# Edge products of a graph layer: fixed ranges of 22 destinations instead of register addresses, separate PSUM banks, no zero products between them

**Trace summary.** How to read it: one execution, slowest core, us unless ns; L and a number is a source line. 1 busy time by engine, 2 the same in 40 slices (tenths; PEclk the granted TensorE clock), 3 DMA queues, 4 the chain that set the end, 5 groups by cost and what they waited for, 6 DMA issues and landing times.

```text
span 382.5 us, 9568 instructions
## 1 busy us (share of the span) xinstructions
PE 342.8 (90%) x2756; PEld 251.0 (66%) x2763; DVE 234.0 (61%) x659; ACT 150.4 (39%) x469; POOL 130.0 (34%) x244
## 2 busy tenths in 40 slices
PE   0599999999899999999999999999999999999910
PEld 0457788999688788885745566656666665567800
DVE  0646638940343325076698877779879998468540
ACT  1235546410121504112814366544556665444600
POOL 8200000500000000052580255456656666455536
PEclk9999999999999999998999999999999999999975
DMA  7941104940299930000042679999999999999006
GB/s 216 250 114 47 41 4 121 210 115 7 72 395 383 386 142 0 0 2 0 0 177 100 222 259 388 385 387 386 382 356 390 385 385 386 388 384 335 3 1 67
DMA packets 52456, 79.11 MB, mean 207 GB/s; under 512 B 3307, under 2 KB 19895, under 8 KB 52408
## 3 DMA queue, kind: packets, MB, share of 16 engines
q1 hardware_dynamic: 50458, 76.81, 57.9%
q0 software_dynamic: 720, 0.64, 1.5%
q10 hardware_dynamic: 1230, 1.05, 1.0%
HBM read 77.21 MB, written 1.30 MB: 205 GB/s over the span
## 4 chain that ended last, share of the span: by engine, by line
PE 85%; DVE 4%; DMA 3%; issue 2%; POOL 2%; ACT 1%; SPq 1%; POOLq 1%; DVEq 0%; ACTq 0%
PE ps L1289 83%; PE ps L1292 3%; DMA reg<-in_L_gnn_Wc_dram 3%; POOL out_dram L594 1%; DVE reg L1282 1%; DVE cols L1151 0%; POOLq L105 0%; DVE reg L1145 0%; SPq L399 0%; DVE colp L1157 0%; ACT reg L623 0%; ACT reg_w L632 0%; POOL reg_w L583 0%; DVE acc L973 0%; DVE rank L1142 0%
## 5 line engine op out<-in xcount | busy, mean ns | idle before, releaser
L1289 PE MATMUL ps<-reg 128*64 128x256 f32 (+6 forms) x1397 | 237.8, 310 | 2.7 <-issue 1.0
L1289 PEld LDWEIGHTS ps<-reg 128*64 128x64 f32 (+5 forms) x1399 | 164.0, 143 | 17.2 <-issue 4.5
L1289 PE MATMUL ps<-reg,reg_w 128*64 (+1 forms) x688 | 155.2, 384 | 1.4 <-issue 1.0
L1289 PEld LDWEIGHTS ps<-reg,reg_w 128*64 128x64 f32 (+1 forms) x688 | 94.0, 139 | 50.7 <-issue 6.5
L583 POOL TENSOR_TENSOR reg_w<-reg_w 128x128 f32 x150 | 76.7, 511 | 77.8 <-ACT reg_w L814 58.9
L1237 DVE SCALAR_TENSOR_TENSOR reg_w<-reg_w,nid,reg 128x128 f32 x167 | 62.2, 376 | 24.2 <-PE ps L1289 18.5
L813 ACT COPY reg_w<-ps 64x128 f32<-64x128 f32 x150 | 39.4, 263 | 62.2 <-PE ps L1289 61.6
L1237 DVE SCALAR_TENSOR_TENSOR reg<-reg_w,reg 128x128 f32 x150 | 60.9, 406 | 0.4 <-issue 0.4
L1289 PE MATMUL ps<-zeros_b 128*128 128x256 bf16 (+2 forms) x226 | 53.8, 307 | 1.3 <-ACT reg L701 0.9
L814 ACT COPY reg_w<-ps 64x128 f32<-64x128 f32 x150 | 39.2, 261 | 3.6
L1289 PEld LDWEIGHTS ps<-zeros_b 128*128 128x128 bf16 x231 | 22.4, 98 | 8.3 <-issue 2.6
(11 more groups left out here) (254 smaller groups left out, 294.3 us busy)
## 6 DMA issues: line engine op xcount, KB each, us to landing
reg<-in_L_ffn_w2s_dram SPq DMA_DIRECT2D x127, 512.0 KB, 11.4
reg<-in_edge_attr_dram SPq DMA_DIRECT2D x13, 336.0 KB
reg<-in_L_gnn_Wc_dram SPq DMA_DIRECT2D x3, 512.0 KB, 8.8
reg<-in_L_gnn_Wn_dram SPq DMA_DIRECT2D x3, 256.0 KB, 5.3
reg<-in_x_dram ACTq DMA_DIRECT2D x1, 512.0 KB
out_dram<-acc SPq DMA_DIRECT2D x1, 512.0 KB
reg<-in_edge_attr_dram SPq DMA_DIRECT2D x13, 39.0 KB
reg<-in_L_mix_w_qkv_dram ACTq DMA_DIRECT2D x1, 384.0 KB, 7.2
```

The lines of the kernel that those rows point to most:

```text
L1289: return e.matmul(to, lhsT, rhs, start=start, stop=stop, skip_group_check=True)
```

**Timings so far.**

- median of 3 runs: 382.61 us (382.58 to 383.47)
- the profiled execution: 384.48 us, of which 382.5 us lie in the recorded span
- TensorE (PE) busy: 342.8 us, 90%
- TensorE's weight loads (PEld): 251.0 us, 66%
- VectorE (DVE) busy: 234.0 us, 61%
- ScalarE (ACT) busy: 150.4 us, 39%
- GpSimd (POOL) busy: 130.0 us, 34%
- share of the last chain on TensorE: 85%

**Computes.**

```
hn  = h @ Wn + bn                       # 625 x 256
et  = e @ We + be                       # 20625 edges, 64 features each
m   = hn[src] + et
agg = segment_sum(m, dst) / count(dst)
h   = relu(layernorm(concat(hn, agg) @ Wc + bc))     # three layers
```

**Patch.** The register addresses go. Each block gets a range of 22 destinations (`WX`) whose first column follows from its number alone (`first_column`), so every address is known when the kernel is built. Where a range crosses a bank's border the product is cut in two (`pieces`). A bank of AT now holds 102 whole destinations without overlap, and ET's two parts meet without one. The zero product between the two edge products is gone, and so are the table `tab_e`, the additions of heads and tails, and the waits that went with them. `jhot` and `dhot` are twice as wide (110 and 22 columns), and the ring holds 6 groups instead of 7, so that group 6's masks now come after the steps on `acc`. VectorE's steps on the indices are rewritten about `first_column`; the flag also covers destinations below the range.

```diff
-HR = 7
+HR = 6
-IDLE = 256
-WX = 11
+WX = 22
 JX = WX * NT
-BD = 92
+BD = 512 // NT
+STEP_E = round(EB * N / ((NB - 0.5) * EB) * 2 ** 13)
+SHIFT_E = 16
+BASE_E = STEP_E // 2 - (WX - 1) * 2 ** 12 + SHIFT_E * 2 ** 13
+
+def first_column(b):
+    return max(0, min(N - WX, (b * STEP_E + BASE_E >> 13) - SHIFT_E))
+
+def pieces(c0, c1, step):
+    cuts = [c0] + [c for c in range(step, N, step) if c0 < c < c1] + [c1]
+    return list(zip(cuts[:-1], cuts[1:]))
...
-            e.wait_ge(E_tail, 1)
-            e.copy(heads, ps[:, 1:7, 0:(WX - 1) * NT].rearrange("p b (d t) -> p b d t", t=NT)).then_inc(heads_ready, 1)
...
-            c(e.tensor_copy(tab_row[:, :, :].rearrange("p f g -> p (f g)"), ps[0:1, 3, 0:2 * NB]))
-            c.wait()
-            c(e.tensor_copy(tab_e[:, :], tab_row[:, 0, :]))
-            c(e.tensor_reduce(out=anyf[:, :], in_=tab_row[:, 1, :], axis=AX.X, op=ALU.max))
+            c(e.tensor_reduce(out=anyf[:, :], in_=ps[0:1, 3, 0:NB], axis=AX.X, op=ALU.max))
...
             for g in range(NG):
+                e.wait_ge(hots, g + 1)
+                e.wait_ge(er_ready, g + 1)
                 for b in blocks(g):
-                    if b % RU == 0:
-                        at = registers(tab_e[0:1, b:min(b + RU, NB)], mybir.EngineType.PE, TOP_E)
-                    at_w, at_e = within(at[b % RU] & 4095, E_TAIL - JX), within(at[b % RU] >> 12, 4096 - WX)
-                    if b == g * EG:
-                        e.wait_ge(hots, g + 1)
-                        e.wait_ge(er_ready, g + 1)
+                    c0, s = first_column(b), b % (HR * EG)
                     for q in range(2 if b < NB - 1 else 1):
-                        s = b % (HR * EG)
-                        mm(ps_flat[:, bass.ds(at_w, JX)], bhot[:, s, :, q], jhot[:, s, :, q], False, False)
-
-                        mm(ps[:, 0, 0:IDLE], zeros_b[:, 0:128], zeros_b[:, 0:IDLE], False, False)
-                        ins = mm(ps_flat[0:EC, bass.ds(at_e, WX)], er[:, 2 * b + q, :], dhot[:, 2 * s + q, :], False, False)
+                        for d0, d1 in pieces(c0, c0 + WX, BD):
+                            o = d0 % BD * NT
+                            mm(ps[:, d0 // BD, o:o + (d1 - d0) * NT], bhot[:, s, :, q],
+                               jhot[:, s, (d0 - c0) * NT:(d1 - c0) * NT, q], False, False)
+                        for d0, d1 in pieces(c0, c0 + WX, 512):
+                            o = 7 * 512 + d0 if d0 < 512 else E_TAIL + d0 - 512
+                            ins = mm(ps_flat[0:EC, o:o + d1 - d0], er[:, 2 * b + q, :],
+                                     dhot[:, 2 * s + q, d0 - c0:d1 - c0], False, False)
                 ins.then_inc(edge_done, 1)
...
-            e.wait_ge(at_ready, AT_V["heads"])
+            e.wait_ge(at_ready, AT_V[0])
```

More of the change, by code:

```diff
@@ L152, in graph_layer @@
         mkvT = sb("mkvT", [MEM, 2, HID])
-        thr = sb("thr", [NB, 7])
+        w0_i = sb("w0_i", [NB, 2], I32)
+        w0 = sb("w0", [NB, 2])
         lim = sb("lim", [NB, 2])
[L155 to L159, removed]
+        tw = sb("tw", [NB, 3])
         tab_any = sb("tab_any", [1, 1], I32)
@@ L208, in graph_layer @@
         jhot = part16(reg, 10958, EP, BF16, HR * EG, JX, 2)
-        dhot = part(reg, 13310, EP, HR * EG * 2, WX)
+        dhot = part(reg, 10958 + HR * EG * JX, EP, HR * EG * 2, WX)
         raw = part(reg, 25768 + 5376, EP, ED, EG * 2 * DE)
@@ L235, in graph_layer @@
         key_o = part(reg_q, 2992, EP, NB, 2)
+        key_u = part(reg_q, 3158, EP, NB, 2)
         AT = part(reg_q, 0, 128, NT, R)
@@ L244, in graph_layer @@
         c_row = part(reg_q, 8320, 128, R)
-        heads = part(reg_w, 5120, 128, 6, WX - 1, NT)
         xf = part(reg_q, 0, 128, NT, D)
@@ L302, in graph_layer @@
         MADE = {n: i + 1 for i, n in enumerate((
-            "ident", "lhs", "e65", "ones", "thr", "iota", "iota2", "below", "row0", "kk", "ones_b", "zeros_b", "bd",
+            "ident", "lhs", "e65", "ones", "w0", "iota", "iota2", "below", "row0", "kk", "ones_b", "zeros_b", "bd",
             "er_ones", "ids", "row65"))}
@@ L318, in graph_layer @@
         edges_end, w_keys, w_hot, w_done = (sem(n) for n in ("edges_end", "w_keys", "w_hot", "w_done"))
-        E_main, E_tail, E_ready, heads_ready, p_c, c_ready, at_ready, at_ready_s, ET_ones, hc_ready = (sem(n) for n in (
-            "E_main", "E_tail", "E_ready", "heads_ready", "p_c", "c_ready", "at_ready", "at_ready_s", "ET_ones", "hc_ready"))
-        AT_V = {b: n + 1 for n, b in enumerate((0, "heads", 2, 4, 6))}
+        E_main, E_ready, p_c, c_ready, at_ready, at_ready_s, ET_ones, hc_ready = (sem(n) for n in (
+            "E_main", "E_ready", "p_c", "c_ready", "at_ready", "at_ready_s", "ET_ones", "hc_ready"))
+        AT_V = {b: n + 1 for n, b in enumerate((0, 2, 4, 6))}
         AT_S = {b: n + 1 for n, b in enumerate((1, 3, 5))}
@@ L386, in at_bank @@
         def at_bank(b):
-            d0, d1 = (b * BD + (WX - 1 if b else 0)), min((b + 1) * BD, N)
-            o = (d0 - b * BD) * NT
+            d0, d1 = b * BD, min((b + 1) * BD, N)
             return (AT[:, :, d0:d1].rearrange("p t d -> p d t"),
-                    ps[:, b, o:o + (d1 - d0) * NT].rearrange("p (d t) -> p d t", t=NT))
+                    ps[:, b, 0:(d1 - d0) * NT].rearrange("p (d t) -> p d t", t=NT))
         @block.sync
@@ L1000, in _ @@
                                          op0=ALU.add, op1=ALU.add))
+                w.wait()
+                w(e.tensor_tensor(key_o, key_o, key_u, ALU.add))
                 w.wait()
@@ L1369, in _ @@
                     tr(ps[0:EP, 2, (j * 2 + q) * NB:(j * 2 + q + 1) * NB], idxf[:, j, q::2], NB)
-            for r in range(2):
-                tr(ps[0:1, 3, r * NB:(r + 1) * NB], tl[:, r:r + 1], NB)
-            tr(ps[0:EP, 3, 2 * NB:3 * NB], tl[:, 2:3].broadcast_to([NB, EP]), NB).then_inc(p_idx, 1)
+            tr(ps[0:1, 3, 0:NB], tw[:, 2:3], NB)
+            tr(ps[0:EP, 3, 2 * NB:3 * NB], w0[:, 1:2].broadcast_to([NB, EP]), NB).then_inc(p_idx, 1)
             w12(0)
```

55 lines of the change are left out of this document (21 added, 34 removed).

**Estimate beforehand.** TensorE's pace in the edge stage was taken as the bound: 165 halves at 0.146 us plus 1.75 make 25.9 instead of 40.2 us; less 0.3 for waits, 14.0 off, from 382.61 to 368.6 us, range 366.6 to 373.6.

**Effect.** New time over old: 0.971, so faster.

The changed kernel took 374.39 us in the median of four runs (370.71 to 377.02), the kernel before 382.6 (382.46 to 383.47): a ratio of 0.971, 95% interval 0.966 to 0.975. It is faster, as forecast, but by 8.2 us in the medians where 14.0 were forecast. The median lies 5.8 us above the point given and 0.8 above the range's end of 373.6, and the four runs spread over 6.3 us where those of before spread over 1. That spread is the first thing to explain. (The ratio counts the two faster of the four runs, whose mean of 371.5 us is inside that range; the profiled execution is the slowest of the four.)

The account below looks back on a forecast made before the run.

Parts of the forecast that it names:

- A half bound by loads, 0.146 us: Edge stage on TensorE: weight loads of 0.058, 0.030 and 0.058 us set each half's time, 0.146 us in sum.
- The cuts, 1.75 us: Edge products cut at bank borders: 35 more bf16 and 6 more fp32 products add 1.75 us to the stage.
- Masks: VectorE's masks in the edge stage: a new group every 1.97 us, the last ready at 84.8 us.
- TensorE bounds by 0.6 us: End of the edge stage: TensorE alone gives 87.2 us, masks alone would allow 86.6.
- the sum's 0.3 us for such waits: Edge stage: 0.3 us taken off the 14.3 us gain for waits on masks, both engines being nearly level.
- Nothing gained or lost outside the stage: Before and after the edge stage: longer masks and dropped steps fall into idle or covered time, no gain counted.
- the clock falls: Rival, edge stage: without zeros TensorE's clock halves, 51.8 us for the stage, 394.2 us in all; chance 0.11.
- the part fall that the rival names: TensorE's clock at half for only part of the time: 373 to 382 us, included in the rival's chance of 0.11.
- the prediction's own signs of being wrong: Edge stage: clock showing 0.5, products 0.17 us apart, or TensorE idling for masks before group 9.
- every term doubles: Price of the clock rival: 51.8 us for the edge stage, 11.6 more than now, 394.2 us.
- Issue as the bound, or an exposed first load: Rival, edge stage: a half takes 0.17 us, stage 30.8, time 373.2 us; chance 0.13 for 371 to 374.
- The wide pass: Rival, edge stage: blocks do not fit their ranges of 22, so the wide pass runs; chance 0.01.

Follow-up runs that it names:

- e7: Changed kernel with 96 instead of 66 columns of weights in most fp32 edge products; 384.41 us, ratio 1.000.
- e9: Changed kernel with only the first 11 of each range's 22 destinations multiplied, at fixed addresses without zeros; 384.33 us, ratio 1.003.
- e1: Changed kernel with the product of 256 zero columns back between the two edge products of each half; 386.04 us, ratio 1.007.
- e6: Changed kernel without the cut of the fp32 product at column 512 (table partly wrong); 369.41 us, ratio 0.964.
- e2: Kernel before with only its zero products between the edge products taken out, register addresses kept; 386.34 us, ratio 1.008.
- e3: Changed kernel with 32 of the 66 feature columns as weights in the fp32 edge product; 417.24 us, ratio 1.088.
- e4: Changed kernel with a product of 128 zero columns between the edge products in groups 10 and 11 only; 369.21 us, ratio 0.963.
- e8: Changed kernel with one product of 256 zero columns in each of the six halves cut at column 512; 370.92 us, ratio 0.967.
- e10: Changed kernel with e8's edit, plus zero products after the attention block's one-column products and spread among products with one row of weights; 370.25 us.
- e0: Changed kernel run again with nothing edited; 373.67 us in the median of six.

**Why the prediction came out as it did.**

*A half bound by loads, 0.146 us.* Right: 0.146 in the changed kernel, and shown by e7 (longer loads, longer half) and e9 (half the stream, same half). The single starts of the loads show the terms themselves: 0.057, 0.028 and 0.060 us apart in the changed kernel and in e9 alike, 0.082, 0.028 and 0.085 in e7, where 0.058, 0.030 and 0.058 were summed. The products do not start in these steps (0.049, 0.036 and 0.060 us apart with wide streams, 0.025, 0.059 and 0.060 with narrow ones): a longer stream delays the product behind it, and the next one makes up for it, since the loads run on. The zeros' price, 0.105 us for a half, is shown by e1.

*The cuts, 1.75 us.* About right in time: group 11, with all the fp32 cuts, takes 2.87 us, the last 0.44 of them at half clock, so about 2.65 at full clock where a plain group takes 1.74; that is 0.9, as summed. In e6, without the twelve fp32 loads, it takes 0.7 less. What I missed is that the clock fell in group 11 in both profiles of the changed kernel.

*Masks.* The pitch of 1.97 and their 17.4 us were right. That TensorE bounds by 0.6 us was not: the chain runs through the masks to group 11, because TensorE, held up nowhere, reached groups 10 and 11 first and waited 0.04 and 0.21 us there (0.10 and 0.27 from start to start, less the usual 0.06). The two engines were level, as said, and the sum's 0.3 us for such waits covers it.

*Nothing gained or lost outside the stage.* Not contradicted: 277.2 against 277.1 us after the first product from AT. But that these agree to 0.1 is luck, since the 277.1 contain the short fall of the earlier trace rows and the 277.2 none, and this stretch varies by more than 2 us from profile to profile. Ahead of the stage 0.3 us was gained: from the last one-column product to the stage 11.15 us pass before and in e2, 10.85 in the six profiles of changed versions with no fall and no fill there (e3 to e7 and e9). The 3.7 us from the copy of ET to the first product from AT hold at full clock (3.7 in e4, e8 and e10); with the fall they became 5.2.

*The clock.* This is the step that failed. The rival "the clock falls" got 0.11 with the argument that "as sparse a stretch held" at 47.7 to 51.1 us. The row was read too hopefully: the same products are the ones behind which the clock fell in both profiles of the changed kernel, in e1's and in e8's (between 51.3 and 55.5 us), four of the twelve profiles with no fill there. (In those four the one-column products began at 49.6 us or later, in the other eight at 49.4 or earlier; why that should matter was not tested.) One execution in which it held is no proof. And the average of 55% over a stage says nothing of its thinnest part. What came is the part fall that the rival names (373 to 382), and one of the prediction's own signs of being wrong, 0.5 in the stage, stood in both profiles: by its clock an execution had the long fall in 7 of 10, and those seven lie 2.7 to 7.3 us above the mean of the other three.

In the profiled one the last 6.2 us of the stage (86.2 to 92.4) ran at half, 2.7 us of them lost (0.26 us for a half instead of 0.145); the zero products behind it, at half clock too, made the way from the copy of ET to the first product from AT 1.5 us longer; and the fall from 52.1 to 55.5 us cost 1.6, since 12.44 us pass from the last one-column product to the stage where 10.85 do without it. With the 1.0 us by which this execution was late before any fall, less the 0.3 gained, that makes 6.5 of the 6.7 us between the forecast span of 368.5 and the measured 375.2. The median of 374.39 lies halfway between an execution at 372.36 and one at 376.43, both with a clock below 0.97. The rival's price was off as well: "every term doubles" gives 0.292 us for a half, and the rows at half clock show 0.26 (0.25 with narrow streams, e2 and e9).

That the cut products of group 11 are the place is shown by e6, which has no long fall without their extra loads, and by e4 and e8, which have none with 24 and with 6 zero products. One thing stays open: the changed kernel itself was not run again in the series of e4 to e6 or of e8, which were on other chips than e0. Against the chip as the cause speaks e7, in e4's series, whose clock fell in group 11 as in the changed kernel.

*The other rivals.* Issue as the bound, or an exposed first load: ruled out at 0.146. But issue does count where register arithmetic stands between products, 0.196 (e2 against e9), and the zero products of the kernel before hid that as well (in its trace the register instructions run while the zeros stream), which I had booked only as the gaps at each fetch of twelve addresses. At half clock it did not show: e2 and e9 both take 0.25 us for a half. The wide pass did not run.

**What to carry to other kernels.**

When fillers are taken out, look for the thinnest stretch of what is left (short waits, products cut at a bank's border, loads with little to stream) and not at the average; a few fillers there, six to 24 here in place of 165, kept most of the gain. With small fp32 products count the weight loads first: the streams were free here, so wider ranges cost TensorE no time, and the clock held longer with them (e9). And judge a change to TensorE's load by several executions with the granted clock beside each time, since one profile at full clock does not show that it holds.

**What the hardware showed that I had not expected.**

- Weights of 32 columns between weights of 128 made a half slower, 0.33 instead of 0.145 us at full clock, and the clock then stayed at half from 66 to 141 us, past the end of the stage (e3).
- Register arithmetic for the addresses held TensorE up when no filler covered it: 0.196 us for a half against 0.145 at fixed addresses, with the same products, at full clock (e2, e9).
- Half the clock did not double a half bound by loads: 0.26 us instead of 0.145 (changed kernel).
- Group 11's cut products, some 2 us of them, were followed by 10.2 us at half clock in the changed kernel and by 20.5 in e7, through groups that had held the full clock earlier in the same stage at the same sequence of products.
